# Causal mask of an attention stage: from a matmul into the score bank to a GpSimd select on the probabilities

## The edit

The masking matmul (line 656) goes. The scores of a diagonal step are exponentiated unmasked, the high and low parts are made as before, and then one `affine_select` on GpSimd writes zeros above the diagonal in both parts, which stand in one tile `prob` now. Value products of a diagonal step wait for that select. The ring has five buffers, the products run three steps behind, the maxima 17 ahead. GpSimd's longer jobs are issued at named steps between the selects, rope's and the weights' in pieces. The projection matmuls are dealt out by how many columns each step already has, and the order of the maxima is turned by one.

```diff
-        order = ((2, 0), (4, 1), (5, 1), (6, 0), (7, 0), (7, 1), (6, 1), (3, 0), (1, 0), (4, 0), (0, 0), (5, 0))
+        order = ((4, 1), (5, 1), (6, 0), (7, 0), (7, 1), (6, 1), (3, 0), (1, 0), (4, 0), (0, 0), (5, 0), (2, 0))
...
-        self.lead = self.n + 6
+        self.lead = self.n + 5
-        self.ring = 4
-        self.lag = 2
+        self.ring = 5
+        self.lag = 3
...
             kt, q0, q1 = HA.main[c]
-            diag = q0 == kt * P
             bank = main_bank(u)
-            mm = pe.matmul(bank[:, 0:q1 - q0], kst[:, j % 4, kt * P:(kt + 1) * P], qst[:, j % 4, q0:q1],
-                           start=True, stop=True)
-            if diag:
-                mm = pe.matmul(bank[:, 0:P], ident16[:], mask_main[:], start=False, stop=True, skip_group_check=True)
-            mm.then_inc(SA.st_ready, 1)
+            pe.matmul(bank[:, 0:q1 - q0], kst[:, j % 4, kt * P:(kt + 1) * P], qst[:, j % 4, q0:q1],
+                      start=True, stop=True).then_inc(SA.st_ready, 1)
...
+        def pool_mask(pool, g, k):
+            kt, q0, q1 = HA.main[k % HA.n]
+            u = HA.slots * g + k
+            if q0 != kt * P:
+                return
+            pool.wait_ge(SA.lo_done, u + 1)
+            diagonal = prob[:, :, u % HA.ring, 0:P]
+            pool.affine_select(out=diagonal, in_=raw(diagonal), compare_op=ALU.is_ge, fill=0.0, base=0,
+                               pattern=[[0, 2], [1, P]], channel_multiplier=-1).then_inc(SA.masked, 1)
...
-            pe.wait_ge(SA.lo_done, u + 1)
+            if q0 == kt * P:
+                pe.wait_ge(SA.masked, MASKS * g + masks_before(k + 1))
+            else:
+                pe.wait_ge(SA.lo_done, u + 1)
...
-        PROJECT_AT = {Q0: range(41, 48), Q1: range(0, 7), K0: range(7, 14), K1: range(14, 21), V0: range(25, 30), V1: range(30, 35)}
-        KEYS_VALUES_AT, TURN_KEYS_AT = range(21, 25), 26
+        PROJECT_AT = {Q0: range(42, 48), Q1: range(0, 6), K0: range(6, 12), K1: range(12, 18), V0: range(21, 29), V1: range(29, 37)}
+        KEYS_VALUES_AT, TURN_KEYS_AT = range(18, 21), 23
...
-        ROPE_DVE_AT, ROPE_HI_AT = (1, 8, 15, 22), (4, 11, 18, 25)
+        ROPE_DVE_AT, ROPE_HI_AT = ((1, 3), (7, 9), (13, 15), (19, 21)), (7, 12, 18, 24)
...
-        WEIGHTS, STACKS = (16, 30, 36), (27, 29, 39, 1)
+        ROPE_POOL_AT = ((2, 4, 9), (8, 10, 14), (15, 16, 19), (20, 22, 25))
+        ADAPTER_ZERO, RESULT_ADD, RESULT = 6, 12, 17
+        WEIGHTS_POOL_AT = ((26, 27, 28), (31, 32, 33), (42, 43, 44))
+        WEIGHTS, STACKS = (9, 24, 36), (26, 28, 40, 3)
...
+        def step_columns(k):
+            (_, s0, s1), (_, m0, m1, _), (_, v0, v1) = (HA.main[(k + 1) % HA.n], HA.max[(k + HA.lead) % HA.n],
+                                                        HA.main[(k - HA.lag) % HA.n])
+            return s1 - s0 + m1 - m0 + 2 * (v1 - v0)
+
+        def shares(slots):
+            count = dict.fromkeys(slots, 0)
+            for _ in range(PROJECTION):
+                k = min(slots, key=lambda k: step_columns(k) + HALF * count[k])
+                count[k] += 1
+            return count
...
+            for k in range(HA.slots):
+                pool_mask(pool, g, k)
+                for i, at in enumerate(ROPE_POOL_AT):
+                    if k in at:
+                        pool_a_rope(pool, g + 1, i, at.index(k))
+                if k == RESULT_ADD and not first:
+                    a_result_add(pool, g - 1)
+                if k == RESULT and not first:
+                    a_result(pool, g - 1)
+                for p, at in enumerate(WEIGHTS_POOL_AT):
+                    if k in at and more >= 2:
+                        pool_a_weights(pool, g + 2, p, (at.index(k),))
```

More of the change, by code:

```diff
@@ L138, in build_program @@
         ident = keep("ident", [P, P], F32)
-        ident16 = keep("ident16", [P, P], BF16)
-        mask_main = keep("mask_main", [P, P], BF16)
         at_raw = keep("at_raw", [P, CC, AK], F32)
@@ L195, in build_program @@
         att = Region(keep.at)
-        phl = att.split("prob", [P, HA.ring, HALF])
+        prob = att("prob", [P, 2, HA.ring, HALF], F32R)
+        phl = [prob[:, s] for s in range(2)]
         y = att("y", [P, T], F32)
@@ L317, in __init__ @@
                 self.y_rows = [sem(f"{n}y_rows{i}") for i in range(2)]
-                self.aux = sem(f"{n}aux")
+                self.aux, self.masked = sem(f"{n}aux"), sem(f"{n}masked")
                 self.w_in = [sem(f"{n}w_in{i}") for i in range(3)]
@@ L322, in __init__ @@
                 self.src_hi, self.src_lo = sem(f"{n}src_hi"), sem(f"{n}src_lo")
-                self.v_hi, self.v_lo, self.fill = sem(f"{n}v_hi"), sem(f"{n}v_lo"), sem(f"{n}fill")
+                self.v_hi, self.v_lo = sem(f"{n}v_hi"), sem(f"{n}v_lo")
                 self.aug_in = [sem(f"{n}aug_in{i}") for i in range(2)]
@@ L491, in pool_start @@
             pool.memset(ident[:], 0.0).then_inc(c_set, 1)
-            pool.memset(mask_main[:], 0.0).then_inc(c_set, 1)
             pool.memset(mask_max[:], 0.0).then_inc(c_set, 1)
             pool.memset(raw(ak_cur[:]), 0.0).then_inc(c_set, 1)
-            pool.wait_ge(c_set, 4)
+            pool.wait_ge(c_set, 3)
             row_minus_column = dict(base=0, pattern=[[-1, P]], channel_multiplier=1)
@@ L498, in pool_start @@
                                **row_minus_column).then_inc(c_set, 1)
-            pool.affine_select(out=mask_main[:], in_=mask_main[:], compare_op=ALU.is_ge, fill=MASKED,
-                               base=0, pattern=[[1, P]], channel_multiplier=-1).then_inc(c_set, 1)
             pool.affine_select(out=mask_max[:, HALF - P:HALF], in_=mask_max[:, HALF - P:HALF], compare_op=ALU.is_ge, fill=MASKED,
                                **row_minus_column).then_inc(c_set, 1)
[L503 to L506, removed]
+            pool.wait_ge(c_set, 5)
+            pool.memset(raw(kst[96:98, :, :]), 1.0).then_inc(c_set, 1)
+            pool.wait_ge(c_set, 6)
+            pool.memset(raw(vst[:, :, :, 2 * HD:VROW]), 1.0).then_inc(c_set, 1)
             for part in range(3):
@@ L519, in dve_start @@
         def dve_start(dve):
-            dve.wait_ge(c_set, 7)
-            dve.tensor_copy(ident16[:], ident[:])
+            dve.wait_ge(c_set, 5)
             for t in range(TT + 2):
@@ L530, in pe_start @@
         def pe_start(pe):
-            pe.wait_ge(c_set, 7)
+            pe.wait_ge(c_set, 5)
             early_products = [mm for part in range(2) for mm in pe_project(wq[part], halves=(0,), out=FIRST_BANKS[part])]
@@ L682, in dve_lo, with masks_before @@
                               raw(phl[0][:, u % HA.ring, 0:q1 - q0]), ALU.subtract).then_inc(SA.lo_done, 1)
+        def masks_before(k):
+            return sum(HA.main[i % HA.n][0] * P == HA.main[i % HA.n][1] for i in range(k))
+        MASKS = masks_before(HA.slots)
+        def pool_mask(pool, g, k):
[7 more added lines that the diff above has]
+                               pattern=[[0, 2], [1, P]], channel_multiplier=-1).then_inc(SA.masked, 1)
         def value_slot(g, j):
@@ L748, in pe_project @@
                                c == CC - 1 and (a, x) == PRODUCTS[-1])
-        PROJECT_AT = {Q0: range(41, 48), Q1: range(0, 7), K0: range(7, 14), K1: range(14, 21), V0: range(25, 30), V1: range(30, 35)}
-        KEYS_VALUES_AT, TURN_KEYS_AT = range(21, 25), 26
-        SCORES_AT, TURN_V_AT = (36, 37), (38, 39)
-        COPY_OUT_AT = {0: Q0, 7: Q1, 14: K0, 21: K1, 30: V0, 35: V1}
-        ADAPTER_EVICT, ADAPTER_OUT_AT = 25, (37, 38)
-        ROPE_DVE_AT, ROPE_HI_AT = (1, 8, 15, 22), (4, 11, 18, 25)
-        ADAPTER_KEYS_DVE, VALUES_AT = 27, (39, 40)
-        RECIPROCALS = 6
-        ADAPTER_EARLY = (37, 38)
-        WEIGHTS, STACKS = (16, 30, 36), (27, 29, 39, 1)
-        DENOMINATORS, STORE, ADAPTER_STORE = 4, 14, 41
-        PROJECTION = 3 * CC
+        PROJECT_AT = {Q0: range(42, 48), Q1: range(0, 6), K0: range(6, 12), K1: range(12, 18), V0: range(21, 29), V1: range(29, 37)}
+        KEYS_VALUES_AT, TURN_KEYS_AT = range(18, 21), 23
+        SCORES_AT, TURN_V_AT = (31, 38), (40, 41)
+        COPY_OUT_AT = {0: Q0, 6: Q1, 12: K0, 18: K1, 29: V0, 37: V1}
+        ADAPTER_EVICT, ADAPTER_OUT_AT = 21, (32, 39)
+        ROPE_DVE_AT, ROPE_HI_AT = ((1, 3), (7, 9), (13, 15), (19, 21)), (7, 12, 18, 24)
+        ADAPTER_KEYS_DVE, VALUES_AT = 25, (41, 43)
+        RECIPROCALS = 7
+        ADAPTER_EARLY = (37, 38)
+        ROPE_POOL_AT = ((2, 4, 9), (8, 10, 14), (15, 16, 19), (20, 22, 25))
+        ADAPTER_ZERO, RESULT_ADD, RESULT = 6, 12, 17
+        WEIGHTS_POOL_AT = ((26, 27, 28), (31, 32, 33), (42, 43, 44))
+        WEIGHTS, STACKS = (9, 24, 36), (26, 28, 40, 3)
+        DENOMINATORS, STORE, ADAPTER_STORE = 7, 19, 41
+        PROJECTION = 3 * CC
+        def step_columns(k):
[8 more added lines that the diff above has]
+            return count
+        PROJECT_SHARE = {job: shares(slots) for job, slots in PROJECT_AT.items()}
         def rope_count(g, i):
@@ L795, in pe_job, with pe_job_step @@
```

(88 more changed lines are left out.)

## The computation

```python
def attn_a(x, w_attn, w_proj, adapter_wte, gating):        # x (2, 1024, 1024), 32 heads of 32
    qkv = einsum('btc,oc->bto', x, w_attn)
    q, k, v = split(qkv, 3)                                # per head
    q, k = apply_rope(q), apply_rope(k)
    scores = einsum('bhqd,bhkd->bhqk', q, k) / sqrt(32)
    scores = where(tril(ones(1024, 1024)), scores, -inf)   # causal
    y = einsum('bhqk,bhkd->bhqd', softmax(scores), v)
    y = y + gate * softmax(q @ adapter_k / sqrt(1024)) @ adapter_v   # 10 adapter keys
    return einsum('btc,oc->bto', y, w_proj)

x = x + attn_a(layernorm(x), ...)
x = x + ffn(layernorm(x), ...)       # base weights, 8 routed low-rank experts
x = x + attn_b(layernorm(x), ...)    # 8 heads of 16, not causal
x = x + ffn(layernorm(x), ...)
```

## Baseline

| | of the profiled execution |
|---|---|
| its time | 1132.52 us |
| span of the slowest core | 1130.7 us |
| PE busy | 1032.1 us (91%) |
| PEld busy | 786.4 us (70%) |
| DVE busy | 750.8 us (66%) |
| ACT busy | 568.6 us (50%) |
| POOL busy | 309.5 us (27%) |
| chain that ended last | PE 68%, DVE 12%, SPq 6%, ACT 5%, DMA 4% |

### One profiled run, no edit

How to read it: one execution, slowest core, us unless ns; L and a number is a source line. 1 busy time by engine, 2 the same in 40 slices (tenths; PEclk the granted TensorE clock), 3 DMA queues, 4 the chain that set the end, 5 groups by cost and what they waited for, 6 DMA issues and landing times.

```text
span 1130.7 us, 15637 instructions; the slowest of 8 cores (1120.9 to 1130.7 us)
## 1 busy us (share of the span) xinstructions
PE 1032.1 (91%) x5304; PEld 786.4 (70%) x5304; DVE 750.8 (66%) x1826; ACT 568.6 (50%) x1175; POOL 309.5 (27%) x189
## 2 busy tenths in 40 slices
PE   2967999999999999999999987889997999998858
PEld 2755777777767777777777754558885888876647
DVE  7735757867867777777777689862574325827752
ACT  4503657767666766666677585761212010217610
POOL 2113332543533524425325102050041000014310
PEclk9989899999999999999999998899998999997969
DMA  7042134243253252343432351627202003125101
GB/s 243 1 103 73 29 88 98 72 106 80 67 124 76 67 128 58 95 105 80 105 75 75 67 128 52 198 69 266 75 1 74 1 4 127 74 54 110 57 1 37
DMA packets 39469, 94.47 MB, mean 84 GB/s; under 512 B 13502, under 2 KB 14558, under 8 KB 39390
## 3 DMA queue, kind: packets, MB, share of 16 engines
q1 hardware_dynamic: 39102, 92.43, 30.3%
q0 software_dynamic: 288, 1.05, 0.2%
HBM read 47.09 MB, written 10.44 MB: 51 GB/s over the span
## 4 chain that ended last, share of the span: by engine, by line
PE 68%; DVE 12%; SPq 6%; ACT 5%; DMA 4%; issue 4%; POOL 1%; ACTq 0%; DVEq 0%; POOLq 0%
PE banks L802 16%; PE banks L1823 14%; PE banks L702 8%; PE banks L587 5%; PE banks L653 4%; SPq L639 3%; PE banks L455 2%; DMA kst<-srck_lo 2%; PE banks L829 2%; PE banks L2057 2%; PE banks L2162 2%; PE banks L1813 2%; ACT prob_hi L674 2%; DVE prob_lo L681 1%; PE banks L2131 1%
## 5 line engine op out<-in xcount | busy, mean ns | idle before, releaser
L665 ACT ACTIVATE banks<-banks 128x512 f32<-128x512 f32 (+3 forms) x384 | 184.7, 481 | 145.4 <-PE banks L656 77.0
L681 DVE TENSOR_TENSOR prob_lo<-banks,prob_hi 128x512 fp32r<-128x512 f32 (+3 forms) x384 | 211.1, 550 | 16.2 <-ACT prob_hi L674 15.6
L674 ACT CAST prob_hi<-banks 128x512 fp32r<-128x512 f32 (+3 forms) x384 | 185.1, 482 | 8.3
L614 DVE CUSTOM_DVE_ANT_0 banks<-banks,mask_max 128x384 f32<-128x384 f32 (+3 forms) x256 | 126.1, 493 | 77.4 <-PE banks L587 76.5
L587 PE MATMUL banks<-kst,qst 96*128 96x512 f32 (+3 forms) x384 | 154.3, 402 | 14.0 <-DMA kst<-srck_lo 9.2
L653 PE MATMUL banks<-qst,kst 98*128 98x512 f32 (+3 forms) x384 | 139.8, 364 | 10.6 <-DVE prob_lo L681 8.4
L802 PE MATMUL banks<-xt_hi,wq_hi 128*128 128x512 f32 x336 | 135.9, 405 | 9.0 <-POOL wq_lo L1029 7.7
L702 PE MATMUL banks<-prob_hi,vst 128*66 128x512 f32 (+3 forms) x384 | 134.4, 350 | 5.2 <-ACT y_out L717 4.4
L617 DVE TENSOR_REDUCE m_part<-banks 128x1 f32<-128x512 f32 x128 | 88.2, 689 | 73.8 <-PE banks L587 73.7
L802 PE MATMUL banks<-xt_lo,wq_hi 128*128 128x512 f32 x336 | 134.6, 401 | 0.0
L802 PE MATMUL banks<-xt_hi,wq_lo 128*128 128x512 f32 x336 | 134.6, 400 | 0.0
(11 more groups left out here) (279 smaller groups left out, 1956.9 us busy)
## 6 DMA issues: line engine op xcount, KB each, us to landing
wq_raw<-w_qkv_dram SPq DMA_DIRECT2D x24, 512.0 KB, 3.9
X<-x_in_dram SPq DMA_DIRECT2D x8, 1024.0 KB, 9.3
qst<-srcq_hi SPq DMA_DIRECT2D x64, 128.0 KB, 2.4
kst<-srck_hi SPq DMA_DIRECT2D x64, 128.0 KB, 2.4
w_raw<-w_base_dram SPq DMA_DIRECT2D x12, 512.0 KB, 5.9
qst<-srcq_lo SPq DMA_DIRECT2D x32, 128.0 KB, 2.4
kst<-srck_lo SPq DMA_DIRECT2D x32, 128.0 KB, 2.4
y<-y_out SPq DMA_DIRECT2D x64, 64.0 KB, 2.0
```

What stands on the lines that cost most here:

```text
L614: dve.tensor_tensor_reduce(out=scores, in0=scores, in1=mask_max[:, HALF - (k1 - k0):HALF], scale=1.0, scalar=LOWEST, op0=ALU.add, op1=ALU. ...
L665: act.activation(scores, scores, ACT.Exp, scale=SCALE_A).then_inc(SA.exp_done, 1)
L674: act.copy(phl[0][:, u % HA.ring, 0:q1 - q0], main_bank(u)[:, 0:q1 - q0]).then_inc(SA.hi_done, 1)
L681: dve.tensor_tensor(phl[1][:, u % HA.ring, 0:q1 - q0], main_bank(u)[:, 0:q1 - q0], raw(phl[0][:, u % HA.ring, 0:q1 - q0]), ALU.subtract).t ...
```

## A guess before measuring

TensorE was taken to bound the attention groups, busy 77.02 of 79 us. About 29 us from the masks and most of 7.5 from the wait for kst, together up to 36, were counted as 27: 1106 us, range 1093 to 1121.

## Measured

Change in run time: +1.8%.

The change made the kernel slower: 1154.95 us median (from 1153.2) against 1133.57 us, ratio 1.0179, 95% interval [1.0146, 1.0211].

What follows compares the result with a forecast made beforehand.

Steps and rivals of the forecast that it cites:

- The step that failed: On GpSimd, 32 added selects a group, 10 to 19 us, hide unless behind long operations, which were cut or moved.
- The rival it named: GpSimd's selects slow VectorE's subtractions; TensorE waits 0.2 us in each of 384 steps: 1180 us at worst; slower over 0.2%: 0.06.
- The mask's price: Diagonal score steps on TensorE: each mask matmul costs 0.13 us, 32 a group, over seven groups about 29 us.
- The second term: Stacks issued one step earlier for maxima needed later take back most of TensorE's wait for kst, 7.5 us in six groups.

## Review

### Why the prediction was wrong

It forecast 1106 us, a gain of 27; the kernel took 1154.95, a loss of 21.

**The main cause.** In the change GpSimd multiplies the previous group's result at step 17 of a group, where before it came to this multiply early and waited for no step. SyncE waits for that multiply before it stores the first head's new y, and SyncE's queue is in order; behind the wait stand the DMAs that bring the next head's negated row maxima, without which TensorE can't start its scores. SyncE's wait for the multiply rose from 40.2 to 92.3 us in six groups, and TensorE came to wait 35.5 us in all for those rows (1.8 before), 16.6 in one piece in the last group. With the multiply moved from step 17 to 12 (and the sum before it from 12 to 6), and nothing else, the kernel took 1120.6 us: 34 us back, a gain over the kernel before. TensorE's waits for the rows fell by 15 us; its granted clock, 0.98 over groups 1 to 6 of the change, was 1.00 with the multiply early. With the maxima also computed and sent one step earlier, as before the change (both moves together), it took 1117.2 to 1118.8 us (ratio to before 0.9835), and the last group's wait was gone.

**The step that failed.** The prediction said of GpSimd's longer operations that they "were cut or put at steps without a mask", and asked only whether they would delay a select. It didn't ask who waits for the moved operations. The multiply wasn't even put at a step without a mask; more to the point, SyncE and all that it had queued waited for it. The prediction had no term for SyncE, and what it left out cost about 37 us: 1154.95 against 1117.2 to 1118.8 us with both moves.

**The rival it named was not what happened.** It feared that the selects would slow VectorE and make the probabilities late. A select took 453 ns, inside its 0.3 to 0.6 us, and VectorE's subtraction kept its 549 ns. TensorE's matmuls waited for a select once, 4.4 us in group 0. With the mask as a matmul again, without selects and with GpSimd's work at the same steps, the kernel took 1158.5 and 1160.0 us, no faster than with them.

**The mask's price was right per step and too high in sum.** It priced the mask matmul at 0.13 us from the starts around it. Without it the same pair of matmuls went from 0.48 to 0.36 us. But it multiplied this by all 32 diagonal steps of seven groups, 29 us, and cut that only together with the gain that it expected from the stacked keys. The mask alone, with the stalls away, was worth about 19 us: with both moves the kernel ran at 0.9835 of the time before, and with the mask as a matmul again at 1.0006. As means over the cores, groups 1 to 6 became 19.3 us shorter, 0.10 a mask, and group 0 didn't (88.3 us with the mask matmul, 89.9 without). In these two kernels, over the first eight steps of a middle group, four of them masked, the time fell from 13.39 to 12.93 us, 0.115 a mask; over steps 36 to 39, two of them masked and without projections, only from 5.52 to 5.45. That TensorE isn't what the step waits for there, is a reading of these two numbers; it wasn't tested.

**The second term held, but it was tied to the later maxima.** TensorE's wait for the stacked keys, 7.5 us before on the slowest core, fell to nearly none in the change and with the multiply early. With the maxima 18 steps ahead again it came back, 4.1 us of it (mean of the cores), and groups 1 to 6 took 473.1 us instead of 467.1. The last group more than took that back: its rows then left ahead of the seven loads of `y_sum`, and it took 78.7 us instead of 87.2.

**What the prediction left at nothing.** It gave no term to the rest of the change: the ring of five, the lag of three, the dealt-out products, the turned order. Means of the cores show two effects that cancel. Without the mask's gain, but with both moves, the time up to the end of group 0 is 9.6 us shorter than before, and groups 1 to 6 are 12.7 us longer, with 21.8 us of idle TensorE instead of 10.6; in the total the ratio is 1.0006, [0.999, 1.0022]. So it is in part luck that the two repaired kernels, 1117 to 1121 us, lie at the upper end of the forecast's range, 1093 to 1121: of the 15 us that both moves gain over the kernel before (means of the cores), 8 come before group 1 and not from the masks.

**Still open.** With the maxima one step earlier but the multiply still at step 17, the kernel took 1156.0 and 1158.3 us, though its last group waited 8.3 us less than in the change; its middle groups were 2 us longer each. The wait for the keys that came back is a third of that; why the waits for the rows grew wasn't resolved. Nor was why the rest of the change shortens the start and lengthens the middle groups.

### What to carry to other kernels

When an operation moves on an engine with slack, follow its semaphore to whoever waits, and then read what stands behind that wait in its queue: an in-order DMA queue turns one late producer into late data for a consumer that has nothing to do with it. A wait that only guards a buffer belongs, if it can, behind the transfers that feed the critical engine; that order wasn't tried here, only an earlier multiply. A total that doesn't move can hide two effects that cancel, so compare stretch by stretch. And a matmul's price is what its removal saves in steps that TensorE bounds; count only those.

### What the runs showed of the hardware that was not expected

- A lower clock comes with TensorE's waits. Around the 16.6 us stall its granted clock was 0.60 over 33 us, a mixture of its two levels (1.2 and 2.4 GHz), and 0.94 in the 35 us after. In the change the longest middle group, 342 to 427 us, had 0.96 and took 84.3 us with 5.3 us of idle TensorE; the one after, 427 to 507 us, had 1.00 and took 80.7 with 4.5 us of it. So 2.8 of the 3.6 us between them are not idle time.
- A tiny DMA is late behind large ones: the rows of the maxima, usually landed in 1.8 to 2.6 us, took 7.98 behind seven loads of 512 KB. With the multiply early they still left behind these loads and took 9.19; with only the maxima one step earlier they left ahead of them and took 1.93.
- Contention between VectorE and GpSimd moved from one to the other, with the order of their starts. Before, VectorE's product of two SBUF tiles (rope's sine) started 0.04 us ahead of GpSimd's rope product: it took 693 ns and GpSimd's 1780. In the change GpSimd's product started 0.3 to 0.9 us ahead in about half of the pieces: it took 1292 ns, and VectorE's 0.99 to 1.57 us. In the other half a select started 0.16 us behind VectorE's product, which kept its 680 ns, and the select took 792 instead of about 400. VectorE's subtraction, which reads one input from PSUM, kept its 549 ns with selects beside it. The Trainium skill, "SBUF — State Buffer", section "Who interferes with whom", says that a VectorE instruction with two SBUF inputs contends with a GpSimd instruction that reads SBUF, and that one with at most one doesn't, outside VectorE's 2-port perf modes. By that, the traces agree.
